# Cross-attention and feed-forward in one program block, 4-bit weights unpacked channel tile by channel tile beside the feed-forward products

### What is the reference?

```python
x = layernorm(x + mamba2(x))                    # x: [2, 256, 512]; 512 tokens, 512 channels
# cross-attention of the 256 tokens of a batch to its 512 context rows
F = rmsnorm(ctx) * fn_w                         # [2, 512, 512]
Q = rmsnorm(x @ Wq.T + bq) * qn_w
K = rmsnorm(F @ Wk.T + bk) * kn_w
x = layernorm(x + softmax(Q @ K.T / sqrt(512)) @ F)
# feed-forward, INTER = 1376, weights in 4 bits with scales and zeros per group of 128 rows
def dequant(qw, qz, sc, g_idx):
    wq = nibbles(qw)                            # eight consecutive rows of a weight in one word
    zq = nibbles(qz) + 1
    return sc[g_idx] * (wq - zq[g_idx])
gu = x @ dequant(gate_up)                       # [512, 2752]
h = silu(gu[:, :1376]) * gu[:, 1376:]
out = layernorm(x + h @ dequant(down))
```

### What was edited?

Attention and feed-forward become one block. The attention part unpacks three parts of the gate and up weights and the feed-forward loop unpacks the others, one part of 128 channels (all 512 rows) for each gate or up product, two or three parts ahead; a ring of four holds high and low parts. Packed weights are loaded with each word repeated over eight partitions, so that channels and rows lie in their natural order: 11 channel tiles instead of 12, with weights read from adjacent columns. Scales and zeros of a part come from eight one-hot products of at most 128 columns. All gathered values use one pair of PSUM banks. The query weights are loaded into a buffer of the Mamba loop before that loop ends, the last addition of the Mamba output moves into the new block and is interleaved with the first layer norm, and the tables and one-hot matrices of both weight matrices are made in the attention part.

```diff
-CHUNKS = [(c, min(c + 512, 2 * FF)) for c in range(0, 2 * FF, 512)]
-FTILES = [(HID * b + k, min(P, (FF - HID * b) // KT)) for b in range(3) for k in range(KT)]
+NF = -(-FF // P)
 ...
+            sp.wait_ge(S["ex"], 4 * 8 * GROUPS)
+            sp.dma_start(csb[:, 0], dram["wq_t"]).then_inc(S["ld_q"], 16)
+            sp.wait_ge(S["ld_q"], 16)
 ...
-            add_group(GROUPS - 1, range(TT))
 ...
-def attention(nc, ctx, dram, x, feat, k_t, ident, neg_half, keep):
-...
-def feed_forward(nc, ctx, dram, x, feat, k_t, ident, neg_half, keep):
-...
+def attend_and_feed(nc, ctx, dram, x, feat, k_t, ident, neg_half, banks, rstd, wq, spare):
+...
+    q_gu = sb("q_gu", [P, KT, 2 * FF], U32)
+    late_dn = sb("late_dn", [P, NF - 8, HID], U32)
+...
+    w_gu = sb("w_gu", [P, 2, KT, P])
+    gu_hi, gu_lo = sb("gu_hi", [P, 4, KT, P], F32R), sb("gu_lo", [P, 4, KT, P], F32R)
+...
+    bank_scale, bank_zero = banks[6], banks[7]
+    bank_x, bank_tq, bank_te, bank_att, bank_row, bank_sco = banks[0:6]
+    out_bank, bank_gate, bank_up = banks[0:4], banks[4], banks[5]
+    def bank_y(t):
+        return (bank_x, bank_tq)[t % 2]
+    def width(f):
+        return min(P, FF - P * f)
+    def part_of(i):
+        return i // 2, (i % 2) * FF + P * (i // 2), width(i // 2)
+            for n in range(3):
+                for kt in range(KT):
+                    for base in (0, FF):
+                        cols = slice(base + cuts[n], base + cuts[n + 1])
+                        sp.dma_start(q_gu[:, kt, cols], replicated(dram["q_gu"][16 * kt:16 * kt + 16, cols]))\
+                            .then_inc(ld_q[n], 16)
+            sp.wait_ge(S["sco"], TT)
+            for f in range(NF):
+                m = width(f)
+                sp.dma_start(q_dn[f][0:m, :], replicated(dram["q_dn"][16 * f:16 * f + m // PACK, :]))\
+                    .then_inc(S["ldq_dn"], 16)
+...
+            def gather_part(i):
+                f, lo, m = part_of(i)
+                reach(pe, S["gu_w"], i)
+                reach(pe, S["dn_w"], f - 1)
+                for kt in range(KT):
+                    ins = nc.tensor.matmul(bank_scale[:, kt * P:kt * P + m], hot_gu[0:12, kt * P:kt * P + P],
+                                           tab_gu[0:12, lo:lo + m], start=True, stop=True)
+                    zero = nc.tensor.matmul(bank_zero[:, kt * P:kt * P + m], hot_gu[32:36, kt * P:kt * P + P],
+                                            tab_gu[32:36, lo:lo + m], start=True, stop=True)
+                ins.then_inc(S["gs"], 1)
+                zero.then_inc(S["gz"], 1)
+            def gather_down(f):
+                m = width(f)
+                reach(pe, S["dn_w"], f)
+                reach(pe, S["gu_w"], min(2 * f + 4, 2 * NF))
+                nc.tensor.matmul(bank_scale[0:m, :], hot_dn[0:30, P * f:P * f + m], tab_dn[0:30, :], start=True,
+                                 stop=True).then_inc(S["ds"], 1)
+                nc.tensor.matmul(bank_zero[0:m, :], hot_dn[32:42, P * f:P * f + m], tab_dn[32:42, :], start=True,
+                                 stop=True).then_inc(S["dz"], 1)
+            def hidden(i, bank):
+                pe.wait_ge(S["gu_hi"], i + 1)
+                pe.wait_ge(S["gu_lo"], i + 1)
+                m = width(i // 2)
+                for kt in range(KT):
+                    ins = split_product(nc, bank[0:m, :], gu_hi[:, i % 4, kt, 0:m], gu_lo[:, i % 4, kt, 0:m],
+                                        xt_hi[:, kt, :], xt_lo[:, kt, :], kt == 0, kt == KT - 1)
+                return ins
+...
+            transpose_x(0)
+            transpose_x(1)
+            project(0)
+            project(1)
+            transpose_q(0)
+            transpose_x(2)
+            score(0)
+            project(2)
+            transpose_q(1)
+            transpose_exponential(0)
+            score(1)
+            pe.wait_ge(S["hot_gu"], 4)
+            gather_part(0)
+            attend(0)
+            transpose_x(3)
+            transpose_q(2)
+            project(3)
+            transpose_exponential(1)
+            score(2)
+            gather_part(1)
+            attend(1)
+            transpose_q(3)
+            transpose_exponential(2)
+            transpose_y(0)
+            score(3)
+            gather_part(2)
+            attend(2)
+            transpose_exponential(3)
+            transpose_y(1)
+            attend(3)
+            transpose_y(2)
+            transpose_y(3)
+            pe.wait_ge(S["xt_lo"], TT)
+            pe.wait_ge(S["hot_dn"], 4)
+            for f in range(NF):
+                reach(pe, S["gate"], f)
+                hidden(2 * f, bank_gate).then_inc(S["g_mm"], 1)
+                if f + 1 < NF:
+                    gather_part(2 * f + 3)
+                reach(pe, S["h"], f)
+                hidden(2 * f + 1, bank_up).then_inc(S["u_mm"], 1)
+                gather_down(f)
+                if f >= 1:
+                    down(f - 1).then_inc(S["dn_in"], 1)
+                if f + 2 < NF:
+                    gather_part(2 * f + 4)
+            down(NF - 1)
+...
+            def high_part(i):
+                m = width(i // 2)
+                act.wait_ge(S["gu_w"], i + 1)
+                if i >= 4:
+                    act.wait_ge(S["u_mm" if i % 2 else "g_mm"], i // 2 - 1)
+                nc.scalar.activation(gu_hi[:, i % 4, :, 0:m], w_gu[:, i % 2, :, 0:m], ACT.Copy)\
+                    .then_inc(S["gu_hi"], 1)
+...
+            def add_group(t):
+                nc.vector.scalar_tensor_tensor(out=x[:, t, :], in0=banks[t][:], scalar=rstd[:, t:t + 1],
+                                               in1=x[:, t, :], op0=ALU.mult, op1=ALU.add).then_inc(S["x_in"], 1)
+                dve.wait_ge(S["x_in"], t + 1)
+                normalize_rows(nc, S["ln"], dve, x, t, stats, mv, var, 3 * t)
+            def normalize_in(t):
+                dve.wait_ge(S["rln"], t + 1)
+                nc.vector.tensor_scalar(x[:, t, :], x[:, t, :], mv[:, t, 0:1], rln[:, t:t + 1], ALU.subtract, ALU.mult)\
+                    .then_inc(S["x1"], 1)
+...
+            def unpack_part(i):
+                f, lo, m = part_of(i)
+                at = lambda t: t[:].rearrange("p (a b) -> p a b", a=KT)[:, :, 0:m]
+                n = sum(lo % FF >= c for c in cuts[1:3])
+                dve.wait_ge(ld_q[n], 16 * 2 * KT)
+                reach(dve, S["dif"], i)
+                reach(dve, S["dn_dif"], f - 1)
+                nc.vector.tensor_scalar(at(nib), q_gu[:, :, lo:lo + m], shift[:], 15, ALU.logical_shift_right,
+                                        ALU.bitwise_and).then_inc(S["nib"], 1)
+                dve.wait_ge(S["nib"], i + 1)
+                dve.wait_ge(S["gz"], i + 1)
+                reach(dve, S["gu_w"], i)
+                reach(dve, S["dn_w"], f - 1)
+                nc.vector.tensor_tensor(at(dif), at(nib), at(bank_zero), ALU.subtract).then_inc(S["dif"], 1)
+                dve.wait_ge(S["dif"], i + 1)
+                dve.wait_ge(S["gs"], i + 1)
+                reach(dve, S["gu_hi"], i - 1)
+                reach(dve, S["gu_lo"], i - 1)
+                nc.vector.tensor_tensor(w_gu[:, i % 2, :, 0:m], at(dif), at(bank_scale), ALU.mult)\
+                    .then_inc(S["gu_w"], 1)
+...
+            for t in range(TT):
+                add_group(t)
+                if t >= 1:
+                    normalize_in(t - 1)
+            normalize_in(TT - 1)
+            dve.wait_ge(S["ldr"], 32)
+            bias(0)
+            scale(0)
+            dve.wait_ge(S["ldt"], 16 * 9)
+            one_hot(nc, dve, S["hot_gu"], idx_gu[:], at_idx[0:36, 0:HID], hot_gu[:], group_gu[:], 4)
+            bias(1)
+            scale(1)
+            maximum(0)
+            bias(2)
+            scale(2)
+            maximum(1)
+            one_hot(nc, dve, S["hot_dn"], idx_dn[:], at_idx[:], hot_dn[:], group_dn[:], 10)
+            unpack_part(0)
+            add_attention(0)
+            bias(3)
+            normalize(0)
+            scale(3)
+            maximum(2)
+            unpack_part(1)
+            add_attention(1)
+            low_y(0)
+            normalize(1)
+            maximum(3)
+            unpack_part(2)
+            add_attention(2)
+            low_y(1)
+            normalize(2)
+            add_attention(3)
+            low_y(2)
+            normalize(3)
+            low_y(3)
+            dve.wait_ge(S["ldq_dn"], 16 * NF)
+            for f in range(NF):
+                b, m = f % 2, width(f)
+                dve.wait_ge(S["g_th"], f + 1)
+                reach(dve, S["h"], f - 1)
+                nc.vector.scalar_tensor_tensor(out=gate[0:m, b, :], in0=gate_th[0:m, b, :], scalar=1.0,
+                                               in1=bank_gate[0:m, :], op0=ALU.add, op1=ALU.mult)\
+                    .then_inc(S["gate"], 1)
+                if f + 1 < NF:
+                    unpack_part(2 * f + 3)
+                dve.wait_ge(S["u_mm"], f + 1)
+                dve.wait_ge(S["gate"], f + 1)
+                reach(dve, S["h_hi"], f - 1)
```

(60 more changed lines are left out.)

796 lines of the change are left out of this document (290 added, 506 removed).

### What did one profiled run look like?

How to read it: one execution, slowest core, us unless ns; L and a number is a source line. 1 busy time by engine, 2 the same in 40 slices (tenths; PEclk the granted TensorE clock), 3 DMA queues, 4 the chain that set the end, 5 groups by cost and what they waited for, 6 DMA issues and landing times. The chain is left out here.

```text
span 1039.0 us, 16486 instructions
## 1 busy us (share of the span) xinstructions
PE 968.4 (93%) x4716; PEld 726.9 (70%) x4716; DVE 805.3 (78%) x1141; ACT 591.9 (57%) x1177; POOL 306.7 (30%) x276
## 2 busy tenths in 40 slices
PE   4999789999999999999999999999999489889996
PEld 3666567777777777777777777777777334378885
DVE  5588769888888888988988888898898568953334
ACT  4654467776776776777677677677675123312111
POOL 0100212423342333324242233324332234422223
PEclk9899899999999999999999999999999789989998
DMA  8113234553444444354445444444532310010001
GB/s 287 61 49 105 73 112 165 147 172 127 155 149 145 158 144 159 127 174 130 147 149 159 144 145 158 134 167 134 171 124 60 96 24 1 1 36 1 1 1 40
DMA packets 95669, 117.67 MB, mean 113 GB/s; under 512 B 7892, under 2 KB 73980, under 8 KB 95118
## 3 DMA queue, kind: packets, MB, share of 16 engines
q1 hardware_dynamic: 95630, 117.20, 35.2%
HBM read 115.74 MB, written 1.44 MB: 113 GB/s over the span
## 5 line engine op out<-in xcount | busy, mean ns | idle before, releaser
L44 PE MATMUL bank<-x_hi,m_w_hi 128*128 128x512 f32 x512 | 206.0, 402 | 8.6 <-DVE m_xs L866 5.1
L961 POOL TENSOR_TENSOR m_o_lo<-m_raw_o,m_o_hi 128x512 fp32r<-128x512 f32 x64 | 82.0, 1281 | 420.2 <-DVE m_y_lo L917 415.2
L44 PE MATMUL bank<-x_lo,m_w_hi 128*128 128x512 f32 x512 | 204.5, 399 | 0.0
L44 PE MATMUL bank<-x_hi,m_w_lo 128*128 128x512 f32 x512 | 204.2, 399 | 0.0
L582 DVE SCALAR_TENSOR_TENSOR m_v<-bank,conv_w,m_v 128x510 f32<-128x510 f32 (+2 forms) x192 | 143.3, 746 | 74.1 <-ACT m_v L818 58.4
L775 ACT ACTIVATE m_ex<-csb,ncs_tok 128x256 f32<-128x256 f32 x256 | 127.7, 499 | 12.7 <-DVE m_sc L845 12.7
L44 PEld LDWEIGHTS bank<-x_hi,m_w_hi 128*128 128x128 f32 x512 | 97.3, 190 | 33.1 <-DVE m_xs L866 6.6
L44 PEld LDWEIGHTS bank<-x_hi,m_w_lo 128*128 128x128 f32 x512 | 97.5, 190 | 23.8
L44 PEld LDWEIGHTS bank<-x_lo,m_w_hi 128*128 128x128 f32 x512 | 97.5, 190 | 22.9
L845 DVE TENSOR_TENSOR m_sc<-m_ex,cb 128x1536 f32<-128x1536 f32 x64 | 112.5, 1758 | 0.0
L44 PE MATMUL bank<-m_o_hi,m_y_hi 128*128 128x512 f32 x256 | 106.0, 414 | 0.6 <-DVE m_y_lo L917 0.6
(11 more groups left out here) (196 smaller groups left out, 1776.4 us busy)
## 6 DMA issues: line engine op xcount, KB each, us to landing
raw_main<-in_w_main SPq DMA_DIRECT2D x64, 512.0 KB, 5.9
csb<-cs_rows SPq DMA_DIRECT2D x64, 512.0 KB, 3.8
csb<-cs_rows SPq DMA_DIRECT2D x64, 256.0 KB, 5.3
m_raw_o<-in_w_out SPq DMA_DIRECT2D x64, 256.0 KB, 5.9
raw<-in_w_side SPq DMA_DIRECT2D x17, 256.0 KB, 2.7
feat<-in_ctx_tok SPq DMA_DIRECT2D x1, 1536.0 KB, 12.0
xt<-in_xt SPq DMA_DIRECT2D x4, 256.0 KB, 5.0
wk<-in_wk_t SPq DMA_DIRECT2D x1, 1024.0 KB, 7.0
```

What stands on the lines that cost most here:

```text
L44: ins = nc.tensor.matmul(out, w, x, start=first and n == 0, stop=last and n == len(pairs) - 1, skip_group_check=extra)
L961: nc.gpsimd.tensor_tensor(o_lo[:, uj % 2, :], raw_o[:, uj % 2, :], o_hi[:, uj % 2, :].bitcast(F32), ALU.subtract).then_inc(S["o_lo"], 1)
```

### How long did it take before?

| what | value |
|---|---|
| measured time, median of 3 runs | 1041.97 us (1041.73 to 1043.38) |
| time of the profiled execution | 1040.78 us |
| its span in the profile | 1039.0 us |
| PE, DVE, ACT, POOL busy | 93%, 78%, 57%, 30% of the span |
| mean granted TensorE clock | 0.969 of full speed |
| last product of the Mamba loop ends | 815.2 us |
| first product of the attention block | 825.5 us |
| first product of the feed-forward block | 914.4 us |

### Faster or slower?

Faster: a run takes 2.2% less time than it did.

The changed kernel takes 1018.61 us (1018.01 to 1019.65), against 1041.85 us for the kernel before in the same comparison: ratio 0.9784, 95% interval 0.9771 to 0.9797. The forecast was 1016 us. The profiled execution of the kernel after spans 1016.2 us, that of before 1039.0 us.

| stage, us | before | after | difference |
|---|---|---|---|
| up to the first addition | 816.5 | 815.7 | -0.8 |
| attention | 97.9 | 70.6 | -27.3 |
| feed-forward products | 114.8 | 120.1 | +5.3 |
| last layer norm and stores | 9.8 | 9.8 | 0.0 |

What follows compares the result with a forecast made beforehand. The prediction took attention to be bound by DVE before the change and by PE after it, and feed-forward by PE. It summed 1042 - 24 (attention) - 2 (feed-forward) = 1016 us, tail unchanged, range 1006 to 1029 us.

Steps and rivals of the forecast that it cites:

- DVE bound: Attention stage before: DVE busy 9.62 of 10 us in a late window, 24 unpackings of three passes sharing its list with softmax.
- PE's own products and transposes: Attention after: four token tiles, each three products of 3.70 us and four sets of transposes of 0.60 us, 54 us.
- the start, cold clock and the end: Attention: about 8 us until the first product, 5 us cold clock and starting waits, 7 us last layer norm and transposes.
- Query weights in place: Attention: query weights already loaded were counted as part of the 24 us saved, with no size of their own.
- the failed step: Feed-forward: one tile fewer, its saving spent on short products, would leave the stage 0 to 3 us shorter.
- should stay just off the path: Feed-forward: DVE's two unpackings a tile, about 7 us beside PE's 10, would not hold up the stage.
- the forecast gain: Feed-forward: 0 to 3 us of gain, entered as 2 us in the sum.
- the strongest way to the other side: Feed-forward: single pair of gather banks and DVE's order add over 2.4 us per tile, ending at 1044 us; slower given 0.03.
- The short products: Feed-forward: 152 one-hot products of at most 128 columns on PE, 0.095 us each, some 13 us.

### Why the prediction held, and where its steps were off

**The main cause.** The kernel went from 1041.85 to 1018.61 us because the unpacking of the gate and up weights left the attention stage, where 24 pieces stood before and three stand now. That stage became 27.3 us shorter, and the feed-forward stage, which took the work over, 5.3 us longer. With 20 unpackings taken out of the kernel before and nothing put in their place, the kernel took 1022.41 us against 1041.48 us, and that stage 80.4 us instead of 97.9. With the one-hot products of those unpackings kept on PE it still took only 1026.63 us, so 14.8 of the 19.1 us hang on the passes on DVE, ScalarE and GpSimd. That DVE was the one that counted is read from the trace, not from a run: it was busy 76.1 of the 97.9 us, and 9.62 of 10 us in a late window. Some of that time DVE was held up: four passes over the queries took 1.82 to 1.84 us each beside a POOL subtraction of the unpacking, and 0.75 us without it, 4.3 us in all. PE's own list was close behind: it was full in a window in the middle of the stage, and its 40 one-hot products were worth the other 4.2 us.

**Attention: right in kind, 3 us too small.** The forecast took the stage to be DVE bound, summed PE's own products and transposes to 54 us, added 20 us for the start, cold clock and the end, and came to 74 us, 24 us less. Measured were 70.6 us, 27.3 us less. The term that was too large was the start: 8 us were taken until the first product, and the trace has 4.2 us from the first addition to the first transpose, because the additions and the layer norm now go token tile by token tile. PE was busy 56.0 us in the stage, near the 54 of the sum, and all of 10 us in two late windows. What the sum did not have is one wait of 3.4 us in the middle, for a copy of ScalarE that stood behind the first unpacking, which DVE finished late: DVE's list still held PE up there.

**Query weights in place: credited, but not by themselves.** The forecast counted them as part of the 24 us. Loaded late again, the kernel took 1019.13 us, within its spread the same. With the additions and the layer norm in the order of before, and the first projection waiting for the tables, it took 1020.91 us; with that and the late load together 1026.15 us. The two changes together are 6.1 us of the stage; with the 17.5 us of the unpackings that is 23.6 of 27.3 us, if the two sums may be added, as they come from different kernels. The rest, some 3.7 us, was not isolated; it holds the fourth unpacking, PE's new order with more banks, and the block boundary.

**Feed-forward: the failed step.** The forecast had the stage 0 to 3 us shorter, on the ground that DVE "should stay just off the path". It became 5.3 us longer, 120.1 against 114.8 us. DVE's busy time was about right (7.8 us in a tile of 10.5 us, 1.1 of them held up, where about 7 were forecast), but the time at which its results come was not looked at. In eight tiles the nibble pass of the down weights began just behind a POOL subtraction and took 1.54 to 1.55 us instead of 0.48. The scale products of the next part, which need the same banks, then waited some 0.42 us each, 3.4 us in all. One more such wait, 2.3 us in the first tile, has no collision in it: the pass took 0.48 us, and no down product stood between. 1.4 us more stood before the last down products. With that one pass moved ahead of the product that makes h, it took 0.48 us, the eight short waits were gone, the stage took 115.4 us and the kernel 1014.56 us. That is still 0.6 us more than the stage before, so even then the forecast gain was not there. The forecast had named this chain as the strongest way to the other side, at over 2.4 us in each tile; measured were 2.3 us in the first tile and 0.4 us in eight others.

**The clock fell behind the first wait.** In the first tile PE waited 2.3 us, and from 898.05 us its products followed each other every 0.43 instead of 0.23 us, at the lower of the two levels (1.2 GHz), up to 901.48 us; the granted clock from 897.7 to 901.5 us was 0.57. Eight steps at 0.2 us each are about 1.6 us. In the four other runs with the merged block, with waits of 2.0 to 3.3 us in that tile, such a slow stretch of five to eight steps is there too; in the kernel before, PE waits 0.4 us at most behind its first product of the stage and has no second slow stretch. No run removed this wait, so its price is read from the steps.

**The short products: cheaper, but not by half.** There are 152, and they were taken at 0.095 us each, some 13 us (152 times 0.095 is 14.4). By that sum the stage had 111 us of work against 110 before, so the gain of 0 to 3 us rested on shorter products costing less. The kernel after has this around one group of eight:

```profile
944.28 0.40 PE L41 MATMUL bank<-a_xt_hi,a_gu_lo 128*128 128x512 f32 x1
944.61 0.23 PE L1189 MATMUL bank<-a_tab_gu,a_hot_gu 12*128 12x128 bf16 x1
...
944.93 0.50 PE L41 MATMUL bank<-a_xt_hi,a_gu_hi 128*128 128x512 f32 x1
945.27 0.40 PE L41 MATMUL bank<-a_xt_lo,a_gu_hi 128*128 128x512 f32 x1
```

The eight take 0.32 us, and the large products ahead of them and behind them take 0.33 and 0.34 us until the next start, instead of 0.23. One group so costs about 0.52 us, and 19 groups about 10 us. Without the waits (7.1 us against 0.6) and the second slow stretch (1.6 us), the stage would be 5.3 - 6.5 - 1.6 = -2.8 us, an estimate at the upper end of the forecast gain. So the count of PE's work was about right; what failed was the supposition that nothing would hold PE up.

The total lay 2.6 us from the forecast because the attention stage gave 3 us more and the feed-forward stage 7 us less than its terms, and the part ahead of both was 0.8 us shorter; that these partly cancel was luck.

### What carries over to other kernels?

What work costs beside a stage depends on the engine that limits the stage: 20 unpackings were worth 19 us in a stage where DVE was the busiest engine. When they are moved to a stage that PE holds, busy shares do not tell whether they are free; follow one tile on the timeline to the instruction that returns a shared bank, and look at what else runs while it does. In this kernel the nibble pass, which reads and writes SBUF, belonged where POOL is still (0.48 us against 1.55), and the passes that read PSUM could stand beside POOL (0.69 us).

### What did the runs show of the hardware?

A DVE `tensor_scalar` of 128x512 words took 0.48 us alone and 1.55 us behind a POOL subtraction of 1.30 us. In the first tile of the kernel after, DVE's pass began 0.05 us ahead of POOL's: it took 0.48 us and the subtraction 1.55. DVE passes with one operand in PSUM took 0.68 to 0.69 us in both cases. A DVE pass with two large operands in SBUF took 0.75 us alone and 1.84 us beside a POOL subtraction of 1.27 us, though it had begun 0.03 us ahead of it.

Two one-hot products ran side by side. In the kernel before, the scale and the zero product of the down weights both read partitions from 0 on and followed each other; in the kernel after the zeros lie at partitions 32 on. Timeline of the two, first before:

```profile
926.90 0.40 PE L1494 MATMUL f_bank<-f_sc_dn,f_hot 30*128 30x512 bf16 x1
...
927.15 0.38 PE L1496 MATMUL f_bank<-f_z_dn,f_hot 10*128 10x512 bf16 x1
```

then after:

```profile
948.02 0.37 PE L1201 MATMUL bank<-a_tab_dn,a_hot_dn 30*128 30x512 bf16 x1
948.02 0.39 PE L1203 MATMUL bank<-a_tab_dn,a_hot_dn 10*128 10x512 bf16 x1
```

They start 0.25 us apart before and at the same time after. From the first of the two to the next large product it is 0.55 us before (926.90 to 927.45) and 0.32 us after (948.02 to 948.34). The Trainium skill, "TensorEngine Tiling (Array Packing)", section "Key Properties", says that different tiles of the array can load weights and multiply in parallel; the trace agrees, as the two products now read different partitions. The two results went into different banks in both kernels, so the banks are not what changed; but the one-hot columns are also adjacent now and lay four apart before, and no run separates the two.
